# A two-layer graph network: the second layer's one-hots span the quad's 56 nodes instead of the tile's 16

## The edit

The one-hots of layer 1 are taken relative to the quad's first node and are 56 wide. Every tile's product writes the whole 9 x 56 bank, the first of the quad with `start`, so the zeroing product, the packed offsets of the tiles and the register reads on TensorE go. `hot` grows from 8 x 16 to 8 x 56 elements a partition, `attr_hot` from 8 x 9 x 16 to 8 x 9 x 56. The number and the order of the other operations stay. The tests that choose between one pass and many are unchanged, apart from the width of a step in the case of many.

```diff
-    g.PASSES1 = g.N // WIN
+    g.PASSES1 = -(-g.N // QUAD_WIN)
...
-            set_passes(nc, g, 1, WIN, g.PASSES1, some1[:])
+            set_passes(nc, g, 1, QUAD_WIN, g.PASSES1, some1[:])
...
-                link(nc.vector.tensor_tensor(off4[:, :, 1:Q], by4[:, :, 1:Q],
-                                             by4[:, :, 0:1].to_broadcast([P, TN // Q, Q - 1]), ALU.subtract))
-                pack(off4, word_f[:], TILE_BITS, g.tile_offs[:])
...
-                link(nc.vector.tensor_scalar(off_f[:], starts, keep, None, ALU.mult))
+                link(nc.vector.tensor_scalar(off4, by4[:, :, 0:1].to_broadcast([P, TN // Q, Q]), keep, None, ALU.mult))
...
-        zero_bf = sb("zero_bf", [P, NA * QUAD_WIN], BF16)
...
-        hot = sb("hot", [P, H, WIN], F32)
-        attr_hot = [sb(f"attr_hot{h}", [P, H, NA, WIN], F32) for h in range(2)]
+        hot = sb("hot", [P, H, QUAD_WIN], F32)
+        attr_hot = [sb(f"attr_hot{h}", [P, H, NA, QUAD_WIN], F32) for h in range(2)]
...
-            pe.wait_ge(zero_made, 1)
...
-                            word = pe.value_load(g.tile_offs[0:1, bass.ds(r * (R // Q) + q, 1)], min_val=0,
-                                                 max_val=2 ** (3 * TILE_BITS) - 1)
                             pe.wait_ge(quad_added, u * 4 + q + 1)
-                            nc.tensor.matmul(quad[:, q, 0:NA * QUAD_WIN], zero_bf[0:1, 0:P], zero_bf[0:1, :],
-                                             start=True, stop=False, skip_group_check=True)
...
-                                off = offset_in(word, t % Q, TILE_BITS, QUAD_WIN - WIN)
                                 pe.wait_ge(feat_in[t], u * 16 + 16)
-                                nc.tensor.matmul(bank[:, :, bass.ds(off, WIN)], feat[:, t, :],
-                                                 attr_hot[t // H][:, t % H, :, :], start=False,
-                                                 stop=(t % Q == Q - 1), skip_group_check=True
-                                                 ).then_inc(feat_used, 1)
+                                nc.tensor.matmul(bank, feat[:, t, :], attr_hot[t // H][:, t % H, :, :],
+                                                 start=(t % Q == 0), stop=(t % Q == Q - 1)).then_inc(feat_used, 1)
...
-                s3, s4 = [P, H, WIN], [P, H, NA, WIN]
+                s3, s4 = [P, H, QUAD_WIN], [P, H, NA, QUAD_WIN]
...
-                nc.vector.tensor_tensor(hot[:], g.cst[:, C_IOTA:C_IOTA + WIN].unsqueeze(1).to_broadcast(s3),
+                nc.vector.tensor_tensor(hot[:], g.cst[:, C_IOTA:C_IOTA + QUAD_WIN].unsqueeze(1).to_broadcast(s3),
                                         g.dst_rel[:, cols].unsqueeze(2).to_broadcast(s3),
                                         ALU.is_equal).then_inc(hot_step, 1)
```

More of the change, by code:

```diff
@@ L54 @@
 GROUP_WIN = 192
-TILE_BITS = 6
 QUAD_BITS = 8
@@ L132, in gnn_kernel @@
         g.dst_rel = sb("dst_rel", [P, g.TN], F32)
-        g.tile_offs = sb("tile_offs", [P, g.TN // QUAD_TILES], I32)
         g.quad_offs = sb("quad_offs", [P, g.RN], I32)
@@ L607, in pack @@
                     link(nc.vector.tensor_scalar(out, words, keep, None, ALU.mult))
-                assert 2 ** TILE_BITS > QUAD_WIN - WIN and 2 ** QUAD_BITS > GROUP_WIN - QUAD_WIN
+                assert 2 ** QUAD_BITS > GROUP_WIN - QUAD_WIN
                 assert 3 * QUAD_BITS <= 24
-                link(nc.vector.tensor_tensor(off4[:, :, 1:Q], by4[:, :, 1:Q],
-                                             by4[:, :, 0:1].to_broadcast([P, TN // Q, Q - 1]), ALU.subtract))
-                pack(off4, word_f[:], TILE_BITS, g.tile_offs[:])
                 link(nc.vector.tensor_tensor(offq, quad_first, quad_first[:, :, 0:1].to_broadcast([P, RN, R // Q]),
@@ L851, in layer1 @@
         mixed = ctx.enter_context(nc.psum_tensor("mixed", [P, 2, 512], F32))
-        zero_made = sem("zero_made")
         move_step = sem("move_step")
@@ L984, in _ @@
         def _(dve):
-            nc.vector.memset(zero_bf[:], 0.0).then_inc(zero_made, 1)
             dve.sem_inc(hot_made, 3)
```

## The program it belongs to

```python
# layer 0: x = layernorm(x + segment_sum(x[dst] * edge_weight, src) @ W.T)
# layer 1, for each edge (src, dst) with nine attributes:
i, j = edge_index[0], edge_index[1]              # src, dst
summand = _tensor_product(x[i], edge_attr, [w0, w1, w2, w3, w4])
out = jax.ops.segment_sum(summand, j, num_segments=x.shape[0])
x = layernorm(x + out / sqrt(10))
```

## Where the time went without the edit

| what | value |
|---|---|
| median of 3 runs | 5708.81 us (5706.08 to 5709.02) |
| profiled execution: time / span | 5706.55 us / 5704.7 us |
| granted TensorE clock, mean | 0.837 |
| TensorE busy | 4550.3 us (80%) |
| VectorE busy | 3348.2 us (59%) |
| ScalarE busy | 510.5 us (9%) |
| GpSimd busy | 3884.9 us (68%) |

### One profiled run, no edit

The page is one execution under the profiler, slowest core; times in us unless marked ns, Lnnn a source line. Parts: engine busy times, 40 slices in busy tenths (PEclk is TensorE's granted clock), DMA queues, the critical chain, the costliest instruction groups (busy, mean ns, idle before and its releaser), DMA issues. The chain is left out here.

```text
span 5704.7 us, 67026 instructions
## 1 busy us (share of the span) xinstructions
PE 4550.3 (80%) x16530; PEld 2978.8 (52%) x16531; DVE 3348.2 (59%) x4111; ACT 510.5 (9%) x954; POOL 3884.9 (68%) x4117
## 2 busy tenths in 40 slices
PE   0006999999999999999997777777777777777776
PEld 0003555555555555555555555555555555555554
DVE  9997887777777777777775333333333333333334
ACT  3330000000000000000002000100100010010002
POOL 0006777777777777777774777777777777777774
PEclk5557999999999999999996777777777777777776
DMA  0001222222222222222223222222222222222222
GB/s 26 0 0 40 53 52 52 52 53 52 52 52 53 52 52 52 53 52 52 52 53 90 56 56 56 56 56 56 57 56 56 56 56 56 56 57 56 56 56 90
DMA packets 145732, 298.91 MB, mean 52 GB/s; under 512 B 69280, under 2 KB 69408, under 8 KB 145328
## 3 DMA queue, kind: packets, MB, share of 16 engines
q0 software_dynamic: 131072, 268.70, 18.5%
q1 hardware_dynamic: 10032, 21.62, 1.2%
q10 hardware_dynamic: 4608, 8.39, 0.4%
HBM read 290.04 MB, written 8.39 MB: 52 GB/s over the span
## 5 line engine op out<-in xcount | busy, mean ns | idle before, releaser
L525 POOL DMA_INDIRECT l_feat<-in_x,l_ids x2048 | 1935.9, 945 | 1073.6 <-issue 1071.5
L567 PE MATMUL l_pre<-onehot,l_feat 128*128 128x512 f32 (+1 forms) x8192 | 2522.2, 464 | 50.2 <-DVE onehot L631 30.0
L908 POOL DMA_INDIRECT feat<-x,ids x2048 | 1932.9, 944 | 636.4 <-issue 569.0
L631 DVE TENSOR_SCALAR onehot<-iota,src_rel,w_row 128x704 f32<-128x704 f32 x2048 | 1928.1, 1004 | 512.4 <-PE l_pre L567 511.2
L567 PEld LDWEIGHTS l_pre<-onehot,l_feat 128*128 128x128 f32 x8192 | 1433.7, 190 | 1138.5 <-issue 1124.6
L1014 DVE TENSOR_TENSOR group<-group,quad 128x504 f32 (+1 forms) x512 | 348.1, 680 | 1679.4 <-PE quad L972 1679.4
L972 PE MATMUL quad<-attr_hot,feat 128*128 128x144 f32 x4096 | 989.7, 360 | 418.7 <-DMA feat<-x,ids 413.9
L972 PEld LDWEIGHTS quad<-attr_hot,feat 128*128 128x128 f32 x4096 | 660.7, 216 | 743.5 <-issue 718.2
L979 PE MATMUL mixed<-group,mix 128*128 128x192 f32 x2304 | 693.4, 487 | 130.6 <-DVE group L1014 130.6
L979 PEld LDWEIGHTS mixed<-group,mix 128*128 128x128 f32 x2304 | 651.5, 306 | 175.0 <-DVE group L1014 175.0
L1000 DVE TENSOR_TENSOR attr_hot<-hot,attr_t 128x1152 f32<-128x1152 f32 x256 | 346.7, 1354 | 45.8 <-DVE hot L994 22.5
(11 more groups left out here) (110 smaller groups left out, 903.3 us busy)
## 6 DMA issues: line engine op xcount, KB each, us to landing
l_feat<-in_x,l_ids POOLq DMA_INDIRECT x2048, 2.5
feat<-x,ids POOLq DMA_INDIRECT x2048, 2.5
attr_in<-in_edge_attr SPq DMA_DIRECT2D x129, 72.0 KB
norm_x<-in_x SPq DMA_DIRECT2D x16, 256.0 KB, 2.6
x<-norm_z ACTq DMA_DIRECT2D x16, 256.0 KB, 2.3
norm_x<-x SPq DMA_DIRECT2D x16, 256.0 KB, 2.7
out<-norm_z ACTq DMA_DIRECT2D x16, 256.0 KB, 2.4
rows_i<-in_src SPq DMA_DIRECT2D x1, 1024.0 KB, 6.8
```

The lines of the kernel that those rows point to most:

```text
L525: pool.indirect_dma_start(feat[z][:, t, :], None, x, bass.IndirectOffsetOnAxis(ap=ids[z][t // H][:, t % H:t % H + 1], axis=0),).then_inc(f ...
L567: last = nc.tensor.matmul(pre[z][:, a:b], feat[z][:, t, :], onehot[t % HOTS][:, a:b], start=(t == 0), stop=(t == R - 1))
L631: last = nc.vector.tensor_scalar(onehot[t % HOTS][:], iota[:, 0:WIN0], g.src_rel[:, col], g.w_row[:, col], ALU.is_equal, ALU.mult)
L908: pool.indirect_dma_start(feat[:, t, :], None, x1, bass.IndirectOffsetOnAxis(ap=ids[t // H][:, t % H:t % H + 1], axis=0),).then_inc(feat_i ...
```

## On the chip

The kernel now needs 1.0% more time.

| | before | after |
|---|---|---|
| median | 5707.76 us (5706.08 to 5709.02, 6 runs) | 5765.66 us (5764.02 to 5766.40, 6 runs) |
| ratio after / before | | 1.0101 (95% interval 1.0088 to 1.0114) |
| span of the profiled execution | 5704.7 us | 5764.8 us |
| granted TensorE clock, mean | 0.837 | 0.950 |

A forecast was written before the change was run, and what follows sets the result against it. GpSimd's gathers were to keep the pace at 19.95 us a row, TensorE's 19.7 just under; the first row's some 5 us, partly given back by shorter end and setup, came on top: 5714 us, between 5697 and 5825.

The forecast's parts named there:

- a slower TensorE loop at a low clock: Layer 1, slower case: clock stays near 0.9 or TensorE's waits don't overlap; 20.7 us a row, 96 us more, about 5805.
- GpSimd's gathers set the pace of layer 1 and go on doing so: Layer 1, 128 rows of 16 tiles: GpSimd's gathers set the pace before the change and keep it after.
- A gather costs 1.247 us, so a row takes 19.95: Layer 1 on GpSimd: 802 gathers in the steady millisecond, 1.247 us each, so 16 take 19.95 us a row.
- Nothing removed lies on the gather chain, so there is no gain: Layer 1: removed zeroing products, register reads and small VectorE operations are off the gather chain, so removing them gains nothing.
- TensorE's loop is 19.7 us, just under 19.95: Layer 1 on TensorE: tile products 14.1 us a row, mixing 3.0, turning 1.2, last addition's wait 1.0, gaps 0.4.
- a tile of 504 columns: TensorE in layer 1: one tile's widened product takes at most 0.88 us, 14.1 us a row.
- mixing: TensorE in layer 1: a row's nine mixing products, 5.35 us before at a low clock, should take 3.0 us.
- turning: TensorE in layer 1: the turning takes 1.2 us of each row's serial loop.
- the wait for the last addition: TensorE in layer 1: the wait for the last addition takes about 1.0 us of each row's serial loop.
- VectorE's work fits: Layer 1 on VectorE: attr_hot twice, two comparisons, four additions and a row addition make about 13.4 us a row, which fits.
- The first row adds about 5 us once: Start of layer 1: the first row's one-hots add some 5 us once, partly given back by shorter end and setup.

## Review

### Why the mechanism of the prediction was wrong: a gather has no fixed price

The measured outcome is 58 us slower (5765.66 against 5707.76, ratio 1.0101). The main cause is VectorE's comparison of the destinations with the iota. It grew from 0.287 to 0.618 us, reads both inputs from SBUF, and holds up GpSimd's gather when it began at least 0.04 us before the gather and still runs 0.13 us after the gather's start. In layer 1 the gathers' busy time grew by 60.3 us while their idle time stayed. With the iota copied to PSUM and nothing else changed in the arithmetic the kernel took 5704.44 us, the time before within the interval.

The forecast was 5714 us, between 5697 and 5825. The measured time lies inside these bounds by luck: their upper part stood for a slower TensorE loop at a low clock, and that didn't happen. The hold-up of the gathers had no term at all.

- *GpSimd's gathers set the pace of layer 1 and go on doing so.* Right. Its idle time is 636.3 us after against 636.4 before.
- *A gather costs 1.247 us, so a row takes 19.95.* This is the step that failed: "So the gathers keep the pace" took the price of a gather as fixed. It also depends on what VectorE reads meanwhile. One gather of 16 took 1.35 us in place of 0.94, in 126 of 128 rows, and another was longer by some 0.08 us, so a row took 20.43 us.
- *Nothing removed lies on the gather chain, so there is no gain.* Right: without the hold-up the changed kernel ties with the one before.
- *TensorE's loop is 19.7 us, just under 19.95.* It fits, by the run with the iota in PSUM, whose row took 19.97 us. The terms: a tile of 504 columns at most 0.88 us, from the weight loads 0.42 us apart, two a tile, 0.84; mixing 3.0, measured 3.19; turning 1.2, measured 1.20; the wait for the last addition 1.0, measured 1.02. The clock rose to 1.00, as forecast.
- *VectorE's work fits.* Right in size: `attr_hot` 4.4 us forecast, 4.354 measured; the comparison at most 0.68, measured 0.618. But the busy time of 13.4 us a row was only asked whether it fits, not whom it blocks.
- *The first row adds about 5 us once.* Not seen: the gathers of layer 1 begin at 3084.6 us before and 3085.3 after, and the stretch behind the last one's start is 64.3 us before and 63.5 after. TensorE's first product of the layer begins 3.0 us later (3091.6 against 3088.6), while the gathers go on filling the 16 slots.
- *The way to the slower side: TensorE's clock near 0.9 makes its loop 20.7 us, 5805 us in all.* It didn't happen: the granted clock was 1.00 in layer 1. The slower side came by another way, and the forecast of 5714 us was 52 us too low.

Why 0.42 us in nearly every row, when a comparison of 0.62 us laid at random against gathers 1.25 us apart would cost far less? It can reach past the point by at most 0.62 - 0.04 - 0.13 = 0.45 us, so as an estimate it would cost 0.45 x 0.45 / (2 x 1.25) = 0.08 us on average. The answer is that the comparison's place is set by the gathers themselves. A row's last gather releases the last product, and from there the additions, the mixing, the turning, eight products and the row's addition follow at fixed times up to the next comparison. In the timeline of after a row's last gather begins at 4003.92 and the next first-half comparison at 4021.34, 17.42 us later; fourteen gathers take 14 x 1.25 = 17.5 us. So it began some 0.08 us before the fourteenth gather, row after row: 126 of the 128 rows had a stretched gather there. Letting the row's addition come after the comparison moved it away, and the kernel took 5714.12 us. With the narrow comparison put back into the changed kernel it took 5710.12 us. With the wide comparison alone put into the kernel before it took 5729.25 us; there the place isn't fixed, as the first comparison of a row begins anywhere from 0.2 us before a gather to 1.0 us after it, and 21.6 us are lost in place of 58. Why it wanders there wasn't tested.

The hold-up was to be seen in the trace of before. Where layer 0 starts, one VectorE operation with both inputs in SBUF runs 2.29 us beside a gather, and that gather takes 2.72 us (timeline of the kernel before):

```profile
472.88 1.32 DVE L618 TENSOR_SCALAR off_f<-tile_start,keep 128x2048 f32<-128x2048 f32 x1
472.94 1.38 POOL L525 DMA_INDIRECT l_feat<-in_x,l_ids  x1 [0.30 <-issue]
474.23 2.29 DVE L619 TENSOR_TENSOR dst_rel<-dst_col,off_f 128x2048 f32<-128x2048 f32 x1
474.62 2.72 POOL L525 DMA_INDIRECT l_feat<-in_x,l_ids  x1 [0.31 <-issue]
477.65 0.94 POOL L525 DMA_INDIRECT l_feat<-in_x,l_ids  x1 [0.30 <-issue]
```

The operation of 2.29 us ends at 476.52; from the gather's point, 474.75, that is 1.77 us, and 0.94 + 1.77 = 2.71. In layer 1 of before the comparison of 0.287 us cost 1.2 us in all, too little to be noticed in a mean of 944 ns.

The Trainium skill, page "SBUF — State Buffer", section "Who interferes with whom", states that a VectorE instruction with two SBUF inputs contends with a GpSimd instruction that reads SBUF, as its second input comes over the shared read interface. The traces agree: the rows' second comparisons lengthened 119 gathers by 9.6 us in all with both inputs in SBUF, and 114 alike lengthened none with one of them in PSUM. The same section reports that `tensor_tensor` didn't stall DMAs in a probe, and infers as the reason that it takes only the read interface while making descriptors needs the write interface. For these indirect gathers the measurement decides otherwise: 0.94 us became 1.35.

What stays open: that the early wait is for the read of the ids is inferred from its early place in the gather and from what the gather reads; no run gave the gather another source of ids. The narrow comparison in the changed kernel was expected at 5716 us, with every row's first comparison counted, and took 5710.12; in 54 rows it began too late to hold up its gather. Operations with one tensor input may lengthen a gather too: the one at 472.94 us in the kernel before (first two lines above) took 1.38 us beside a `tensor_scalar` of 1.32 us, and ended 0.12 us after it. No run here followed that up.

### What to carry to other kernels

When gathers issued by GpSimd pace a stage, look at the maximum of their duration beside the median, and at what VectorE runs at the starts of the long ones. A VectorE operation with both inputs in SBUF is priced by its length and by where it falls in the gathers' period, even when VectorE has time to spare; put one input in PSUM or move the operation. When durations are fixed and the stage is paced by one engine, such a meeting can repeat in every round, so count it at its worst, not at its average.

### What the runs showed of the hardware

- In layer 1 a gather of 128 rows was held up by the comparison with two SBUF inputs only where that began at least 0.038 us before the gather and ran on past a point 0.13 us (0.124 to 0.132) after its start, and then by what was left of the comparison there.
- A comparison that began from 0.038 us before to some 0.04 us after the gather's start left it at 0.94 us and was itself longer by up to 0.08 us (0.69 for 0.62, 0.36 for 0.28). One that began later in the gather cost nothing (a gather from 4007.67 us took 0.94 us with a comparison starting at 4008.45 us).
- An operation as long with one input in PSUM (0.621 us), and one seven times as long (4.35 us), left the gathers at 0.944 us.
- TensorE's clock was granted at 1.00 (the upper level, 2.4 GHz) in the steady part of layer 1, where TensorE was busy for 921 us of 1000, against a mean of 0.75 before, where it was busy for 765, and the nine mixing products took 3.19 us in place of 5.35.
